# Variance on all partitions and a root by logarithm and exponential, in three layer norms of a four-layer model

## What was changed

In softmax_input, graph_features and sigmoid_input, the variance of a tile becomes one product with mean_w stationary and the squares moving: [128, 384], the same in every partition. ScalarE takes the logarithm of it with eps5, drains, and takes the exponential with a scale of -0.5, which gives one over the root, in SBUF. The root, VectorE's reciprocal and the spread products go. VectorE's multiply reads rstd from SBUF, where it now is [128, 3, 384], and waits for the exponential. TensorE waits to overwrite a variance bank until the logarithm has read it, instead of until the multiply has. ScalarE loads the table set that holds both functions at the start of each of the stages. The other layer norms are as they were.

The diff, for softmax_input; in the other two functions it is the same but for the names of the loops and banks:

```diff
-        rstd = sb("rstd", [P, DEEP, TT])
+        rstd = sb("rstd", [P, DEEP, T])
...
                         pe.wait_ge(sq_summed, v + 1)
                         if v >= 2:
-                            pe.wait_ge(normalized, v - 1)
-                        for t in range(TT):
-                            mm = pe.matmul(k.PS[:, 2 + v % 2, t:t + 1], sq[:, v % DEEP, 0, t * P:(t + 1) * P],
-                                           k.mean_w[:, 0:1], start=True, stop=True)
-                        mm.then_inc(var_ready, 1)
+                            pe.wait_ge(logged, v - 1)
+                        pe.matmul(k.PS[:, 2 + v % 2, :T], k.mean_w[:], sq[:, v % DEEP, 0, :], start=True, stop=True)\
+                          .then_inc(var_ready, 1)
...
-                    if 2 <= s <= NV + 1:
-                        v = s - 2
-                        pe.wait_ge(inverted, v + 1)
-                        for t in range(TT):
-                            mm = pe.matmul(k.PS[:, 2 + v % 2, P + t * P:2 * P + t * P],
-                                           rstd[:, v % DEEP, t:t + 1].broadcast_to([P, P]), k.ident[:],
-                                           start=True, stop=True)
-                        mm.then_inc(spread, 1)
...
             def _(act):
+                act.preload_act_table_set("natural_log_exp_and_others")
...
                         if v >= DEEP:
-                            act.wait_ge(spread, v - DEEP + 1)
-                        act.activation(rstd[:, v % DEEP, :], k.PS[:, 2 + v % 2, 0:TT], ACT.Sqrt, bias=k.eps5[:])\
-                           .then_inc(rooted, 1)
+                            act.wait_ge(normalized, v - DEEP + 1)
+                        act.activation(rstd[:, v % DEEP, :], k.PS[:, 2 + v % 2, :T], ACT.Ln, bias=k.eps5[:]).then_inc(logged, 1)
+                        act.drain()
+                        act.activation(rstd[:, v % DEEP, :], rstd[:, v % DEEP, :], ACT.Exp, scale=-0.5)\
+                           .then_inc(inverted, 1)
...
-                    if 1 <= s <= NV:
-                        v = s - 1
-                        dve.wait_ge(rooted, v + 1)
-                        dve.reciprocal(rstd[:, v % DEEP, :], rstd[:, v % DEEP, :]).then_inc(inverted, 1)
                     if 2 <= s <= NV + 1:
                         v = s - 2
-                        dve.wait_ge(spread, v + 1)
-                        root = k.PS[:, 2 + v % 2, P:P + T].rearrange("p (o t) -> p o t", o=1).broadcast_to([P, KC, T])
+                        dve.wait_ge(inverted, v + 1)
+                        root = rstd[:, v % DEEP, :].rearrange("p (o t) -> p o t", o=1).broadcast_to([P, KC, T])
                         dve.tensor_tensor(tile(v), tile(v), root, ALU.mult).then_inc(normalized, 1)
```

More of the change, by code:

```diff
@@ L2254, in _ @@
                         if v >= DEEP:
-                            act.wait_ge(spread, v - DEEP + 1)
-                        act.activation(rstd[:, v % DEEP, :], k.PS[:, DEEP + v % DEEP, 0:TT], ACT.Sqrt, bias=k.eps5[:])\
-                           .then_inc(rooted, 1)
+                            act.wait_ge(normalized, v - DEEP + 1)
+                        act.activation(rstd[:, v % DEEP, :], k.PS[:, DEEP + v % DEEP, :T], ACT.Ln, bias=k.eps5[:]).then_inc(logged, 1)
+                        act.drain()
+                        act.activation(rstd[:, v % DEEP, :], rstd[:, v % DEEP, :], ACT.Exp, scale=-0.5)\
+                           .then_inc(inverted, 1)
             @block.sync
@@ L2298, in _ @@
                            .then_inc(centered, 1)
-                    if 1 <= s <= NG:
-                        v = s - 1
-                        dve.wait_ge(rooted, v + 1)
-                        dve.reciprocal(rstd[:, v % DEEP, :], rstd[:, v % DEEP, :]).then_inc(inverted, 1)
                     if s >= 2:
                         v = s - 2
-                        dve.wait_ge(spread, v + 1)
-                        root = k.PS[:, DEEP + v % DEEP, P:P + T].rearrange("p (o t) -> p o t", o=1)\
-                                .broadcast_to([P, KC, T])
+                        dve.wait_ge(inverted, v + 1)
+                        root = rstd[:, v % DEEP, :].rearrange("p (o t) -> p o t", o=1).broadcast_to([P, KC, T])
                         n = g.NN[:, :, v * T:(v + 1) * T]
@@ L3141, in _ @@
                             mm.then_inc(q_ready, 1)
-                    if 2 <= s <= NT + 1:
-                        v = s - 2
-                        pe.wait_ge(inverted, v + 1)
-                        for t in range(TT):
-                            mm = pe.matmul(k.PS[:, 2 + v % 2, P + t * P:2 * P + t * P],
-                                           rstd[:, v % DEEP, t:t + 1].broadcast_to([P, P]), k.ident[:],
-                                           start=True, stop=True)
-                        mm.then_inc(spread, 1)
                     if s >= 3:
```

47 lines of the change are left out of this document (16 added, 31 removed).

## What the kernel has to compute

```
def _ln_t(v, eps=1e-5):
    m = jnp.mean(v, axis=-1, keepdims=True)
    s = jnp.var(v, axis=-1, keepdims=True)
    return (v - m) / jnp.sqrt(s + eps)
...
t = _to_tokens(x)
t = t + _L2_attn_ref(_ln_t(t), ...)
t = t + _L2_ffn_ref(_ln_t(t), ...)
t = t + _L3_attn_ref(_ln_t(t), L3_attn_q_weight)
t = t + _L3_ffn_ref(_ln_t(t), ...)
```

## The kernel as it stood

| | us |
|---|---|
| Median of three runs | 5541.01 (5525.89 to 5549.51) |
| Profiled execution | 5545.61, its span 5543.8 |
| Softmax input | 3057 to 3160 |
| Graph's features | 3451 to 3515 |
| Sigmoid input, first image | 4314 to 4370 |
| Sigmoid input, second image | 4652 to 4701 |

### One profiled run, no edit

The page is one execution under the profiler, slowest core; times in us unless marked ns, Lnnn a source line. Parts: engine busy times, 40 slices in busy tenths (PEclk is TensorE's granted clock), DMA queues, the critical chain, the costliest instruction groups (busy, mean ns, idle before and its releaser), DMA issues. The chain is left out here.

```text
span 5543.8 us, 51619 instructions
## 1 busy us (share of the span) xinstructions
PE 4723.3 (85%) x14958; PEld 2624.9 (47%) x14959; DVE 3434.4 (62%) x5148; ACT 2126.5 (38%) x3464; POOL 2317.8 (42%) x2114
## 2 busy tenths in 40 slices
PE   5787788988878888799899899596999899996798
PEld 3333333433323333355455655464555555555576
DVE  2999999999999999679387365264232101003232
ACT  2666666656656666232232222111222222112232
POOL 2888898888889888302111100461000000003111
PEclk7999999999999999999999899798999999995899
DMA  2434443443444443100100001110112000001222
GB/s 85 153 111 145 141 124 123 131 128 117 131 141 130 130 136 109 61 31 6 50 30 15 31 4 42 22 16 15 58 43 89 2 0 2 0 8 36 64 73 93
DMA packets 222219, 391.88 MB, mean 71 GB/s; under 512 B 35986, under 2 KB 205752, under 8 KB 217116
## 3 DMA queue, kind: packets, MB, share of 16 engines
q1 hardware_dynamic: 213852, 383.83, 21.6%
q0 software_dynamic: 8128, 5.27, 0.6%
HBM read 337.13 MB, written 58.23 MB: 71 GB/s over the span
## 5 line engine op out<-in xcount | busy, mean ns | idle before, releaser
L934 POOL TENSOR_TENSOR DBU<-DU,BB 128x461 f32<-128x461 f32 (+1 forms) x1280 | 1372.3, 1087 | 291.7 <-DVE PS L978 279.3
L624 PE MATMUL PS<-G,ident 128*128 128x461 f32 (+1 forms) x2560 | 1138.1, 570 | 385.2 <-DVE G L989 382.5
L978 DVE TENSOR_TENSOR_SCAN PS<-PS,HC,DBU 128x461 f32<-128x461 f32 (+1 forms) x1024 | 1149.5, 1168 | 3.9 <-ACT PS L796 2.5
L796 ACT ACTIVATE PS<-DT,alog 128x461 f32<-128x461 f32 (+1 forms) x1280 | 825.1, 645 | 727.5 <-DVE PS L978 726.7
L624 PEld LDWEIGHTS PS<-G,ident 128*128 128x128 f32 x2560 | 451.9, 190 | 1034.8 <-DVE G L989 822.7
L989 DVE TENSOR_TENSOR G<-PS,CB 128x461 f32<-128x461 f32 (+1 forms) x1280 | 786.6, 625 | 3.4 <-PE PS L624 3.4
L3074 DVE TENSOR_TENSOR X<-X,PS 128x768 f32 x12 | 11.5, 954 | 554.0 <-PE PS L3041 554.0
L3030 PE MATMUL PS<-QT,N 128*128 x864 | 310.1, 486 | 5.5 <-ACTq L3047 5.5
L3041 PE MATMUL PS<-AT,XT 128*128 128x384 f32 x864 | 310.4, 487 | 0.0
L1367 POOL TENSOR_TENSOR X<-X,FF x12 | 42.5, 3542 | 636.7 <-ACT EV L1362 636.7
L978 DVE TENSOR_TENSOR_SCAN PS<-PS,DBU 128x461 f32<-128x461 f32 (+1 forms) x256 | 271.7, 1106 | 57.8 <-POOL DBU L934 55.7
(11 more groups left out here) (446 smaller groups left out, 7459.0 us busy)
## 6 DMA issues: line engine op xcount, KB each, us to landing
BB<-proj_dram SPq DMA_DIRECT2D x256, 461.0 KB, 4.0
CB<-proj_dram SPq DMA_DIRECT2D x64, 922.0 KB, 6.0
BB<-proj_dram SPq DMA_DIRECT2D x64, 460.0 KB, 4.7
ew<-in_l_w SPq DMA_DIRECT2D x16, 1024.0 KB, 5.7
CB<-proj_dram SPq DMA_DIRECT2D x16, 920.0 KB, 5.9
w_fc<-in_l_w_fc SPq DMA_DIRECT2D x4, 2048.0 KB, 11.7
XI<-xi_dram SPq DMA_DIRECT2D x8, 928.0 KB, 5.0
xi_dram<-XI SPq DMA_DIRECT2D x8, 922.0 KB, 6.5
```

Of the source, the lines that this page charges most:

```text
L624: pe.matmul(PS[:, j, :wide(g)], k.ident[:], G[:, S % 4, :wide(g)], start=False, stop=(n == DS - 1))\
L796: act.activation(DA(S), DT[:, j, :wide(g)], ACT.Exp, scale=w.alog[:, chunk(g)[1], j, n:n + 1]).then_inc(da_done, 1)
L934: pool.tensor_tensor(DBU[:, S % 4, :wide(g)], DU[:, j, :wide(g)], BB[:, 2 * u + n % 2, :wide(g)], ALU.mult).then_inc(dbu_done, 1)
L978: dve.tensor_tensor_scan(flow(HS(S), g), flow(DA(S), g), flow(DBU[:, S % 4, :wide(g)], g), start, ALU.mult, ALU.add).then_inc(h_done, 1)
```

## On the chip

The edit saved 1.1% of the run time.

The changed kernel took 5475.07 us (median of 4 runs, 5474.64 to 5480.33) against 5545.26 for the kernel before (4 runs): ratio 0.9888, 95% interval 0.987 to 0.9907. Its profiled execution spans 5473.4 us against 5543.8, 70.4 less. (One of the fifteen runs of the kernel before in that set took 8327 us, at a granted clock of 0.551, and is not in the ratio.) In the later sets the kernel before had medians of 5527 to 5535, so some 14 us of the first figure are probably not the change's, though the two intervals overlap; much of what follows tells the two apart.

The account below looks back on a forecast made before the run. The prediction took the order of waits, not one busy engine, as the bound. Savings of 23.9 (softmax), 6.4 (graph) and 13.4 (sigmoid) sum to 43.7 us; 44 off the 5541.0 median gives 5497, range 5478 to 5524.

Parts of the forecast that it names:

- the 0.30 foretold: Sigmoid input: TensorE's idle 0.94 us before the third transpose falls to 0.30, part of 1.33 us saved a step.
- The loop of mean, subtract, square, addition and variance: Graph's features: a loop over two steps sets the period; 6.65 us falls to 5.96, 2.98 a step.
- rival D: Softmax input, other stages: the dip after the second split goes, other dips and tails shorten; gain 53, 5488 us; chance 0.06.
- Softmax input: Softmax attention's input: TensorE's idle 0.74 us goes, step 5.58 becomes 4.0; 23.9 us saved in sum, ends 18 and 27.
- piece 10 at half clock: Softmax input's end: piece 10 kept at 5.4 us, so 6.2 saved from there on; at full clock 8.9.
- Graph's features: Graph stage: 0.34 us saved nine times, 3.1, plus 0.9 at the start and 2.4 at the tail; sum 6.4.
- The clock rival (C): All four stages: fewer products leave TensorE at the half clock level throughout, so slower, 5624 us; chance 0.03.
- Sigmoid input: Sigmoid attention's input: 1.33 us saved in each of five steps, 6.7 an image, 13.4 for two images.
- Rival B: VectorE's multiply and GpSimd exclude each other; 4.3 us lost in the graph stage; gain 38, 5503 us; chance 0.12.
- Rival A: Chains stay, TensorE's idle 0.74 and 0.64 remain, only slots go; gain 20, 5521 us; chance 0.12.
- Rival E: ScalarE: squares might need another table set and load one each tile; given no chance.
- The rule on short products: TensorE: 1 to 64 columns cost some 25 ns each, six records 0.15 us, so the change would add 18 us.

Follow-up runs that it names:

- second profiles: The kernel before and the changed kernel, each run and profiled again with no edit: 5536.50 us and 5471.20 us.

## Looking back

### Why the prediction held, and where its terms were off

**The mechanism** was right where TensorE had waited. In the softmax and sigmoid inputs the spread and VectorE's multiplication behind it ended its waits; with both gone the steps are 3.88 for the 4.0 foretold and 5.05 for 5.06, with no other wait than the 0.30 foretold. For the graph's features the prediction's sentence that no stage is bound by one busy engine was wrong: their inner steps were TensorE's own work from end to end. The loop of mean, subtract, square, addition and variance that the prediction took for the bound was just as long, which is why 2.95 came for the 2.98 foretold: TensorE's own step fell by 0.69, from 3.32 to 2.63, and the loop, now the bound, gives back 0.3 of it as waiting for GpSimd.

**Where the number lay.** The range was 5478 to 5524, and the median of 5475.1 is 3 us below it; 5541.0, from which I had counted, times the measured ratio of 0.9888 is 5479, just inside. A gain of 56 us is nearer to rival D's 53 than to the 44 that I forecast: most of its content (the dip on piece 10, shorter openings and tails) is what came, and I had given it 0.06.

**Softmax input:** 26.8 for 23.9. Pieces up to 4, with the opening, saved 5.8 (4.7 foretold); piece 4 to 8, 32.1 to 24.1, 8.0 (9.1): piece 7 still meets the lower clock, 3.77 us; piece 8 to 10, 13.3 to 9.7, 3.7 (3.9, though the terms 2.5, 4.4 and 2.4 add to 9.3 and so to 4.0); from piece 10 on 9.2, for which I took 6.2. That is the mis-sized term: I kept piece 10 at half clock, and the full-clock value that I had worked out beside it (8.9) is what came. Part of rival D was thus the likelier case. That the dip had followed TensorE's idle time, as D has it, is not shown: piece 10 still has 1.65 of idle time ahead of it, and runs at the upper clock.

**Graph's features:** 8.6 for 6.4. Six inner steps saved 2.2, or 0.37 each (0.34 foretold; the mean at 3470.05 is that of tile 5 and not 4, counted from 0, and nothing hangs on it). The opening gave 2.2, not 0.9: the products run at the upper clock 8.8 us after the first mean instead of 11.4. (The clock rose after 7.7 to 9.3 us in the six profiles with this stage's new normalization, and after 11.5 and 12.0 in the two of the kernel before.) The tail and its last steps gave 4.1, where I had 3.4. The larger thing I did not foresee: the old stage could stay at the lower clock for its whole length, 24.5 us more, in five of ten runs of a kernel whose graph part was the old one. The clock rival (C) had this mechanism with its sign turned round; the kernel before was the one exposed to it, though rarely (by their times at most 3 of 31 runs in the first set and 2 of the 10 beside them); kernels with a part of the change met it more often, and why stays open. With the graph's new normalization no run shows it.

**Sigmoid input:** 7.6 and 8.9 for 6.7. The five steps gave 1.34 each, as foretold; the rest is in the opening (first mean to first product of w_q, 12.1 to 11.5) and behind the last piece. The profile on record was a good case of the old stage: in the other four profiles with the old sigmoid input it took 50.6 to 51.0 and 49.6 to 49.8, with the first products of w_q of image 1 at the lower clock (5.2 to 5.5 instead of 2.83 us), and the change is worth 10 to 11 there. So the 13.4 for the two images was the other mis-sized term: 16.5 on record, 20.5 between the second profiles.

**ScalarE and VectorE:** logarithm 0.58 (0.58 foretold), exponential 0.52, drain under 0.1. Rival B exists, as shown, and in the graph's features the multiplication does meet an addition of GpSimd in loop after loop, the one for the mean and not that of the squares; but a meeting lengthens it by 0.23 and not by 0.95, and the loop by nothing, so its 4.3 for the graph stage did not come. Rival A falls with the idle 0.74 that is gone. Rival E: one table load a stage.

**The total:** against its own execution the forecast was 5501.9, and it came to 5475.2: 26.7 off. Of these 22.4 are the edge sums' stall in the profile on record (27.7 less the 5.3 given back), -7.1 the slower work ahead of the softmax input, 8.2 the terms above (2.9 + 2.2 + 3.1), and 3.2 small shifts elsewhere. Sized by the runs of one chip, the change is worth 56, and I had 44. The second profiles agree: between the two "again" columns of the table the four stages give 27.3 + 9.2 + 10.8 + 9.7 = 57.0, though these two were taken on different chips.

**The rule on short products.** The price that I took from the rows held, and not the 0.15 that the rule gave for the six one-column records without their weight loads: the three one-column products and three spread products left a slot of 1.34, and the wide product took 0.65 of it.

### What to carry to other kernels

A result computed with a token on each partition and then spread by TensorE costs its products, and, where the engines have to hand it on in order, a wait; where a product against a constant matrix gives it on all partitions at once, the step shrinks to TensorE's own work or to the next chain, if the nonlinear part fits on an engine that has time (ScalarE's pair 1.1 us, VectorE's reciprocal 2.5 us). Before a difference is explained, profile the kernel before a second time: here 28 us of the 70 lay in code that nobody had touched. And ask of each stage which clock it was granted in several executions: the old graph stage took 54 us where the clock rose and 79 where it did not.

### What the hardware showed that I had not expected

- TensorE can be busy 68 of 68 us and be granted 0.50 of its clock throughout. With the one-column products doubled it stayed there in twelve of twelve runs, by their times; with a 384-column product added in their place it left it in four of four, on another chip, though both hold the engine about as long.
- The same program took 27.7 us longer in one stretch of one execution: 17 are idle time of TensorE, with gaps of 0.2 to 0.9 us marked "issue" between products that wait for nobody, and 10 a lower granted clock. Thirteen other profiles have no such long stretch.
- VectorE's 128x768 multiplication with two SBUF operands took 1.18 us instead of 0.95 when GpSimd's addition had begun 0.6 us before it, and the addition kept its 1.00.
- VectorE's float32 reciprocal takes 2.54 us for 128x384, against 0.95 for a two-operand instruction on 128x768.
